# Three of sixteen B-row multiplies of a state-space scan computed on GpSimd, from a ScalarE copy of the row

## The edit

States 4, 9 and 14 of each group get their product `bx` from GpSimd. ScalarE copies the spread B row of such a state from PSUM into one SBUF row (`b_row`), behind the C-row copy and the decay of two states earlier. GpSimd issues the multiply behind its own product `hc` of two states earlier. VectorE leaves these multiplies out, and its scan waits for GpSimd's semaphore instead. TensorE's reuse of a B bank waits for the copy instead of the multiply. GpSimd's steps of groups 1 to 3, before a hardware loop, are written out.

```diff
+POOL_INPUTS = (4, 9, 14)
+POOL_AHEAD = 2
...
+        b_row = hT[:, 0, :]
...
+        def wait_bx(engine, q, n):
+
+            if n in POOL_INPUTS:
+                engine.wait_ge(bx_by_pool, by_pool(q, n))
+            else:
+                engine.wait_ge(bx_ready, by_dve(q, n))
...
-                def step(k, n, ring_new):
+                def b_times_input(q, n):
+
+                    pool.wait_ge(b_copied, by_pool(q, n))
+                    pool.wait_ge(h_ready, q * N + n - 3)
+                    pool.tensor_tensor(bx[n % 4], b_row, gate[:, q * GT:(q + 1) * GT], ALU.mult).then_inc(bx_by_pool, 1)
+
+                def step(q, n, ring_new):
+                    k = q * N + n
                     pool.wait_ge(h_ready, k + 1)
                     pool.wait_ge(c_copied, k + 1)
...
                     pool.tensor_tensor(hc[:, n % 4, :], hs[:, n % 4, :], c_row[:, n % 4, :],
                                        ALU.mult).then_inc(hc_ready, 1)
-
+                    if n + POOL_AHEAD in POOL_INPUTS:
+                        b_times_input(q, n + POOL_AHEAD)
+
+                pool.wait_ge(dg_ready, 1)
                 for n in range(N):
-                    step(n, n, n < 4)
-                with pool.Fori(1, GROUPS) as q:
+                    step(0, n, n < 4)
+                pool.wait_ge(dg_ready, DVE_DELTAS)
+                for q in range(1, GROUPS):
                     for n in range(N):
-                        step(q * N + n, n, False)
+                        step(q, n, False)
...
+                def copy_b(q, n):
+
+                    act.wait_ge(b_spread, q * N + n + 1)
+                    if isinstance(q, int) and by_pool(q, n) == 1:
+                        pass
+                    else:
+                        act.wait_ge(bx_by_pool, by_pool(q, n) - 1)
+                    nc.scalar.copy(b_row, ps[:, n % 2, :]).then_inc(b_copied, 1)
...
                     for n in range(N):
-                        copy_c(q * N + n, n, False, False)
+                        copy_c(q, n, False, False)
                         decay(q + (n + 1) // N, (n + 1) % N)
+                        copy_b_ahead(q, n)
...
                 def spread_b(q, n, first=False):
                     if not first:
-                        pe.wait_ge(bx_ready, q * N + n - 1)
+                        before_q, before = (q, n - 2) if n >= 2 else (q - 1, n - 2 + N)
+                        if before in POOL_INPUTS:
+                            pe.wait_ge(b_copied, by_pool(before_q, before))
+                        else:
+                            pe.wait_ge(bx_ready, by_dve(before_q, before))
...
                 def b_times_input(q, n, ring_new=False):
+                    if n in POOL_INPUTS:
+                        return
                     dve.wait_ge(b_spread, q * N + n + 1)
...
                 def scan(q, n, first):
                     k = q * N + n
-                    dve.wait_ge(bx_ready, k + 1)
+                    wait_bx(dve, q, n)
```

More of the change, by code:

```diff
@@ L91, with by_pool, by_dve @@
 assert HEAD + LOOPS * UNROLL == NT - TAIL and UNROLL % RING == 0 and UNROLL % 6 == 0
+def by_pool(q, n):
+    return q * len(POOL_INPUTS) + sum(m <= n for m in POOL_INPUTS)
+def by_dve(q, n):
+    return q * (N - len(POOL_INPUTS)) + sum(m not in POOL_INPUTS for m in range(n + 1))
 def past(value):
@@ L274, in macaron_block @@
         b_spread, c_spread, c_copied, decay_ready = sem("b_spread"), sem("c_spread"), sem("c_copied"), sem("decay_ready")
+        b_copied, bx_by_pool = sem("b_copied"), sem("bx_by_pool")
         bx_ready, h_ready, hc_ready, hc_summed = sem("bx_ready"), sem("h_ready"), sem("hc_ready"), sem("hc_summed")
@@ L591, in decay, with copy_c @@
                     nc.scalar.activation(to, from_delta, ACT.Exp, scale=neg_a[:, n:n + 1]).then_inc(decay_ready, 1)
-                def copy_c(k, n, first, ring_new):
+                def copy_b(q, n):
[5 more added lines that the diff above has]
+                    nc.scalar.copy(b_row, ps[:, n % 2, :]).then_inc(b_copied, 1)
+                def copy_c(q, n, first, ring_new):
+                    k = q * N + n
                     act.wait_ge(c_spread, k + 1)
@@ L599, in copy_c, with copy_b_ahead @@
                     nc.scalar.copy(c_row[:, n % 4, :], ps[:, 2 + n % 2, :]).then_inc(c_copied, 1)
+                def copy_b_ahead(q, n):
+                    if n + POOL_AHEAD in POOL_INPUTS:
+                        copy_b(q, n + POOL_AHEAD)
                 act.wait_ge(decay_padded, 1)
@@ L607, in mamba @@
                         act.wait_ge(pool_delta_ready, GROUPS - DVE_DELTAS)
-                    copy_c(n, n, n < 1, n < 4)
+                    copy_c(0, n, n < 1, n < 4)
                     decay((n + 1) // N, (n + 1) % N)
+                    copy_b_ahead(0, n)
                 with act.Fori(1, GROUPS - 1) as q:
                     for n in range(N):
-                        copy_c(q * N + n, n, False, False)
+                        copy_c(q, n, False, False)
                         decay(q + (n + 1) // N, (n + 1) % N)
+                        copy_b_ahead(q, n)
                 for n in range(N):
-                    copy_c((GROUPS - 1) * N + n, n, False, False)
+                    copy_c(GROUPS - 1, n, False, False)
                     if n + 1 < N:
                         decay(GROUPS - 1, n + 1)
+                    copy_b_ahead(GROUPS - 1, n)
             def hi_part(e):
@@ L920, in mamba @@
                     if n == N - 1:
-                        pe.wait_ge(bx_ready, GROUPS * N)
+                        pe.wait_ge(bx_ready, by_dve(GROUPS - 1, N - 1))
+                        pe.wait_ge(b_copied, by_pool(GROUPS - 1, N - 1))
                         for q in range(GROUPS - 1):
```

## What the kernel has to compute

```python
delta_A = jnp.exp(jnp.einsum('bld,dn->bldn', delta, A))
delta_B_x = jnp.einsum('bld,bln,bld->bldn', delta, B_p, gate)

def step(h, inp):
    a, bx = inp
    h = a * h + bx
    return (h, h)
_, hs = jax.lax.scan(step, h0, (delta_A..., delta_B_x...))
y = jnp.einsum('lbdn,bln->bld', hs, C_p)
```

## Where the time went without the edit

| | |
|---|---|
| median of 3 runs | 515.05 us (512.15 to 517.25) |
| profiled execution, its own time | 516.03 us |
| its span in the profile | 513.9 us |
| busy: TensorE, VectorE, ScalarE, GpSimd | 430.1, 311.0, 253.5, 277.4 us |
| busy in 250 to 280 us (inside the scan, 30.00 us): TensorE, VectorE, ScalarE, GpSimd | 26.74, 30.00, 20.05, 21.74 us |
| granted clock of TensorE in that stretch | 1.00 |
| C-row copy on ScalarE (L599), mean | 0.586 us, 64 times |
| decay on ScalarE (L591), mean | 0.696 us, 64 times |
| state times C row on GpSimd (L431), mean | 1.294 us, 64 times |

### Profiler output for the unedited kernel

How to read it: one execution, slowest core, us unless ns; L and a number is a source line. 1 busy time by engine, 2 the same in 40 slices (tenths; PEclk the granted TensorE clock), 3 DMA queues, 4 the chain that set the end, 5 groups by cost and what they waited for, 6 DMA issues and landing times.

```text
span 513.9 us, 8795 instructions
## 1 busy us (share of the span) xinstructions
PE 430.1 (84%) x2127; PEld 288.7 (56%) x2128; DVE 311.0 (61%) x822; ACT 253.5 (49%) x573; POOL 277.4 (54%) x257
## 2 busy tenths in 40 slices
PE   1999899999999279678989898868379999999940
PEld 1855688888988034222222222252348898888840
DVE  5753344444444383699999999976834444444415
ACT  1364445454545223766766666635115454444413
POOL 3001777777744343067767777753057776776333
PEclk9997899999999669859999999998569999999995
DMA  7910111111210500000000000002011111112016
GB/s 284 355 71 5 52 47 48 44 42 44 44 28 14 163 1 1 1 1 0 2 0 0 0 1 0 1 1 82 2 27 51 45 49 36 48 42 44 18 58 195
DMA packets 21465, 25.00 MB, mean 49 GB/s; under 512 B 3517, under 2 KB 15812, under 8 KB 21440
## 3 DMA queue, kind: packets, MB, share of 16 engines
q1 hardware_dynamic: 16448, 15.38, 9.2%
q0 software_dynamic: 4992, 9.32, 6.7%
HBM read 17.34 MB, written 8.26 MB: 50 GB/s over the span
## 4 chain that ended last, share of the span: by engine, by line
PE 58%; DVE 19%; issue 8%; ACT 7%; DMA 4%; POOL 2%; SPq 1%; ACTq 0%; DVEq 0%; POOLq 0%
PE ps L794 13%; DVE ring_space L1215 10%; PE ps L765 7%; PE ps L767 7%; PE ps L766 7%; PE ps L785 6%; PE ps L840 3%; PE ps L692 3%; DMA ring_space<-expert_rows 2%; ACT shared L599 2%; POOL shared L431 2%; PE ps L760 2%; PE ps L679 2%; PE ps L738 1%; DVE x L1127 1%
## 5 line engine op out<-in xcount | busy, mean ns | idle before, releaser
L372 POOL DMA_INDIRECT xg<-xn_rows,get_i x78 | 80.0, 1025 | 88.9 <-DVE get_i L1082 58.7
L1100 DVE TENSOR_TENSOR hidden<-ps,hidden 128x256 f32<-128x256 f32 x156 | 59.0, 420 | 92.0 <-ACT hidden L518 71.1
L380 POOL DMA_INDIRECT expert_rows<-ysb,put_i x78 | 78.7, 1008 | 50.7 <-DVE ysb L1108 32.1
L431 POOL TENSOR_TENSOR shared<-ring_space,shared 128x512 f32<-128x512 f32 x64 | 82.8, 1294 | 30.7 <-DVE ring_space L1215 30.3
L518 ACT ACTIVATE hidden<-ps 128x256 f32<-128x256 f32 x156 | 51.5, 383 | 75.8 <-PE ps L767 75.7
L794 PE MATMUL ps<-w_down,hT 128*128 x624 | 82.4, 275 | 0.0
L888 PE MATMUL ps<-shared,consts 128*128 128x512 f32 x128 | 73.2, 654 | 9.6 <-POOL shared L431 7.5
L794 PEld LDWEIGHTS ps<-w_down,hT 128*128 128x128 f32 x624 | 75.8, 192 | 0.1
L765 PE MATMUL ps<-w_hi,xT_hi 128*128 x156 | 69.0, 442 | 0.8 <-issue 0.8
L525 ACT COPY hT<-ps 128x512 f32<-128x512 f32 x78 | 45.8, 587 | 35.1 <-PE ps L785 35.1
L767 PE MATMUL ps<-w_hi,xT_lo 128*128 x156 | 62.8, 403 | 0.0
(11 more groups left out here) (156 smaller groups left out, 632.6 us busy)
## 6 DMA issues: line engine op xcount, KB each, us to landing
w_lo<-in_experts SPq DMA_DIRECT2D x8, 512.0 KB, 7.4
ring_space<-expert_rows SPq DMA_DIRECT2D x12, 256.0 KB, 4.5
xn_rows<-xn SPq DMA_DIRECT2D x8, 256.0 KB, 3.0
w_down<-in_experts SPq DMA_DIRECT2D x1, 2048.0 KB, 11.9
xg<-xn_rows,get_i POOLq DMA_INDIRECT x78, 2.6
expert_rows<-ysb,put_i POOLq DMA_INDIRECT x78, 2.3
x<-in_x_rows SPq DMA_DIRECT2D x4, 256.0 KB, 4.3
gate<-expert_rows SPq DMA_DIRECT2D x4, 256.0 KB, 5.2
```

The costliest lines, as they stand in the source:

```text
L372: pool.indirect_dma_start(out=xg[:, r, :], out_offset=None, in_=xn_dram[l], in_offset=bass.IndirectOffsetOnAxis(ap=get_i[:, t:t + 1].bitca ...
L380: pool.indirect_dma_start(out=y_dram[l], in_=ysb[:, t % RING, :], in_offset=None, out_offset=bass.IndirectOffsetOnAxis(ap=put_i[:, t:t + 1 ...
L431: pool.tensor_tensor(hc[:, n % 4, :], hs[:, n % 4, :], c_row[:, n % 4, :], ALU.mult).then_inc(hc_ready, 1)
L1100: dve.tensor_tensor(hact[:, slot % 2, half], ps[:, UP_BANK[slot % 2], half], gelu[:, slot % 2, half], ALU.mult).then_inc(hact_done, 1)
```

## Forecast, written ahead of the run

VectorE bounds the scan stage. Twelve multiplies removed save 7.0 us, but waits outweigh them: 7 x 0.44 - 3 x 0.15 + 2 x 0.2 = about +3.0 us, so 518.1 us, range 514.5 to 521.5 us.

## Measured

New time over old: 1.0068, so slower.

| | before | after |
|---|---|---|
| median of 25 executions | 515.05 us (512.15 to 517.25) | 518.18 us (515.25 to 520.38) |
| profiled execution, own time / span | 516.03 / 513.9 us | 516.31 / 514.5 us |
| first scan of the stage starts | 221.13 us | 217.89 us |
| last `y_add` of the stage starts | 339.25 us | 339.69 us |
| between the two | 118.12 us | 121.80 us |

The ratio after to before is 1.0068, with a 95% interval of 1.0051 to 1.0085: slower by 0.7%, about 3.5 us. The two profiled executions are only 0.3 us apart because the one of after came 3.2 us sooner to its first scan, ahead of all that the change touches. (In the six traces of this case the first scan starts between 217.89 and 221.13 us.) So stages are compared here from the first scan to the last `y_add`, the point where VectorE takes up the last group's sum: 3.68 us longer.

A forecast was written before the change was run, and what follows sets the result against it.

The forecast's parts named there:

- The bound: Scan stage: VectorE has no gap; a 1.13 us scan and 0.58 us multiply make 1.71 us for each of 64 steps.
- The wait: Scans fed by GpSimd: chain of 3.86 us against VectorE's 2.84 us, so about 1.02 us waited to save 0.58 us.
- the hand-off from GpSimd back to VectorE: Last link of GpSimd's chain, from the end of its product to VectorE's scan: some 0.08 us.
- The cover: An extra VectorE operation cuts a wait by 0.58 us: three `y_add` gain 0.15 us each, two SBUF-only multiplies lose 0.2 us.
- No give-back: Nothing returns the waited time, since VectorE has no other slack and is the bound before and behind the scan.
- The loop written out on GpSimd: GpSimd's written-out steps change little: its product starts 0.08 us behind the scan in either form.
- ScalarE and TensorE: ScalarE's third operation fits beside its 0.59 and 0.70 us in a step, and TensorE keeps idle time.
- The slower alternative: GpSimd's multiply collides each time with VectorE's, stretched 0.36 us: 4.3 us more, 522.4 us; chance of over 1% slower 0.18.

## Afterwards

### Why the prediction was right, and which of its terms was off

The kernel became 0.7% slower, 518.2 us after 515.05 us, because GpSimd handed over the twelve products of B row and `delta*gate` (states 4, 9 and 14 of four groups) too late: the scans that needed them waited 10.5 us in all, and the twelve multiplies taken from VectorE had been worth 7.0 us. That the lateness comes from the place of these products in GpSimd's program is shown by two runs. With the product issued ahead of, instead of behind, the product of states and C row of two states earlier, the kernel took 511.3 us; with copy and product issued three states ahead instead of two, it took 510.9 us. In neither did any of the twelve scans wait, and the operations were the same.

- **The bound.** The forecast took VectorE as the engine without a gap in the scan stage, at 1.13 us for a scan and 0.58 us for a multiply. That held: where no scan waited, with the product issued ahead of the other one, a group of sixteen states took 26.25 us in VectorE's loop instead of 27.99 us (from one `y_add` to the next), which is shorter by 3 x 0.58 us.
- **The wait.** It forecast a chain of 3.86 us (scan, two GpSimd products, hand-offs) against 2.84 us of VectorE's own work, a wait of 1.02 us. Measured ahead of states 9 and 14, from the slot in which the scan would have started (without the extra multiply of the first group): 1.15 us in the two groups that VectorE runs as a loop, 0.99 to 1.00 us in the written-out ones.
- **The term that was mis-sized** is the hand-off from GpSimd back to VectorE, "some 0.08 us", carried over from the other direction. It was 0.03 us where VectorE's code is written out and 0.19 us in its loop. With VectorE's loop written out the scan stage became 0.97 us shorter in one execution, and the waits of the former loop groups were as short as those of the others. The six waits in the loop came out 0.8 us longer in all than forecast, the other six within 0.1 us of it: this is why the stage grew by 3.7 us, where 3.0 us had been forecast. The times of whole executions, 3.1 us apart in their medians and 3.5 us by the ratio, lie between; that the forecast of 518.1 us met the median of 518.2 us to 0.1 us is in part luck.
- **The cover.** It forecast that one more VectorE operation between the two scans shortens a wait by 0.58 us. It did: 0.47 and 0.48 us instead of 1.07 us, and 0.32 us instead of 0.91 us, in the idle times printed ahead of state 4. In the first group, where a `gate*delta` multiply that reads SBUF alone gives this cover and collides with a GpSimd product, a loss of about 0.2 us for each of two states had been forecast: the waits with the stretch of that multiply were 0.83 and 0.76 us against the 0.58 us saved, a loss of 0.25 and 0.18 us.
- **No give-back.** It forecast that nothing catches up afterwards. The waits less the multiplies (3.5 us), with the one stretched multiply (0.2 us), make up the growth of the stage, 3.7 us.
- **The loop written out on GpSimd** was forecast to change little, since a product starts 0.08 us behind the scan in either form. Alone it gave 514.45 us, ratio 0.9995 (0.997 to 1.0019). The reason given holds for thirteen of a group's sixteen products; the first three started 0.15 to 0.18 us behind the scan in GpSimd's loop, which cost nothing: VectorE's scans had no idle time there.
- **ScalarE and TensorE** were forecast to have room. The copy of the B row ended at least 1.2 us before GpSimd took it up, no scan but the stage's first, which waits in the kernel before as well, waited for a decay, and TensorE was busy for 25.68 of the 30 us between 250 and 280 us (26.74 us in the kernel before).
- **The slower alternative**, GpSimd's multiply stretched each time by 0.36 us to 522.4 us in all, did not happen: eleven of the twelve took 1.26 to 1.28 us and one 1.73 us. Only VectorE operations with both inputs in SBUF collided with it, and the scan stage has four of these, all in its first group. The page "SBUF — State Buffer" of the Trainium skill, section "SBUF: two separate sides", says that a VectorE operation with two SBUF inputs and a GpSimd operation that reads SBUF take one port pair as an exclusive lock for the whole instruction. The traces agree: VectorE's multiply reading PSUM and SBUF stayed at 0.67 us beside GpSimd's work, and the SBUF-only one took up to 1.55 us.

For the two kernels with the product issued earlier 508 us had been expected, and they took 511.3 and 510.9 us. That expectation priced the removed waits and left out what GpSimd's products, moved to another moment, would meet: the SBUF-only multiplies of the first group (0.9 and 1.5 us), and the end of the stage, which now waited for GpSimd's last products (0.9 and 0.4 us). In the first of the two, TensorE's late spreads of the B row took another 0.55 us.

### What to carry to other kernels

Moving work from the bounding engine to one with idle time pays only if its result is there when the bounding engine comes to it: write the chain from the last thing that the new producer must wait for to the consumer, with everything that stands ahead in the producer's program, and set it against the bounding engine's own time between the same two points. Here 3.86 against 2.84 us told the sign, though GpSimd had 0.44 us idle in each step of 1.71 us. When such a move comes out slower, try the place of the operation in the producer's program before giving the move up: one swap turned 0.7% slower into 0.8% faster.

### What the runs showed of the hardware that was not expected

- A wait that ends late cost more in VectorE's hardware loop. After GpSimd's product ended, VectorE's scan started 0.03 us later in written-out code and 0.19 us later in its loop; writing out the loop brought 0.03 us there too (one execution). Where nothing has to be waited for, loop and written-out code keep the same pace, 1.71 us for a step. It is no rule for every loop: GpSimd, which waits for each scan in the kernel before, started 0.08 us behind it in thirteen of sixteen steps of its own loop, as in written-out code, and 0.15 to 0.18 us behind it in the first three. What makes the difference was not tried.
- The collision of VectorE and GpSimd goes both ways, and the times are those of one waiting for the other to end. In the kernel before, a GpSimd product that started at 228.78 us beside an SBUF-only VectorE multiply took 1.63 us instead of 1.27 us: it ended at 230.41 us, 1.21 us behind 229.20 us, where VectorE went on to its next operation. Where the GpSimd product came first (226.18 to about 227.41 us in the kernel with the product issued ahead), the VectorE multiply that started at 226.44 us ended at 227.99 us, which is 0.58 us behind the product's end.
- A 128x512 float32 multiply took 1.27 us on GpSimd and 0.67 us on VectorE, or 1.23 and 0.58 us from start to start in a row. The Trainium skill's page "GPSIMD Engine Reference", section "Engine selection", puts two-input elementwise operations at about twice the time on GpSimd; the traces here agree, with 1.9 to 2.1.
